# A first batch with its own order over eight banks, and low halves of weights from GpSimd

## What was changed

Batch 0 gets a table `FIRST` that names the bank of each of its units, over all eight banks (six rotating ones and the two accumulators, which batch 0 does not use otherwise). TensorE scores the first four units before it transposes the second query tile, and the order of the exponentials' scores, the maxima and batch 1's transposes is new. VectorE's row statistics of batch 1 move behind all maxima, the rotation of batch 1's second query tile and of its keys moves behind the first quotient, and `low_keys(1)`, which releases the stacking DMAs, moves behind the residual. ScalarE takes batch 0's queries before the weight halves and spreads the halves over the step. The low halves of the base matrix `w` and of the last matrix `b` no longer come from negation and an adding DMA; GpSimd subtracts them, in six 128x1024 operations at the end of its ANX step. `expand_f` lies in `spread` now, not in `probs1`. Functions that pass a bank (`maxima_of`, `high_queries`, `low_keys` and others) now look it up by batch; those lines are left out.

```diff
+FIRST = ([(0, "qkT", 2, 1), (0, "qkT", 0, 5)] + [(0, "scores", k, (0, 2, 3, 4)[k]) for k in range(4)] + [(0, "qkT", 1, 1)]
+         + [(0, "scores", 4 + k, (0, 5, 6, 7, 1, 2, 3, 4, 0, 5, 6, 7)[k]) for k in range(12)] + [(0, "maxT", 0, 1)]
+         + [(0, "st", k, (2, 3, 4, 1)[k]) for k in range(4)] + [(0, "maxT", 1, 0)]
+         + [(0, "st", 4 + k, (5, 6, 7, 2, 3, 4, 1, 0)[k]) for k in range(8)]
+         + [(0, "pv", 0, 6), (0, "pv", 1, 7), (1, "qkT", 0, 5), (0, "pv", 2, 2), (0, "pv", 3, 3), (0, "proj", 0, 2),
+            (1, "qkT", 1, 0), (0, "proj", 1, 3), (1, "qkT", 2, 1), (0, "yT", 0, 4), (0, "yT", 1, 5)])
+def first_held(b, kind, n):
+    at = FIRST.index((b, kind, n, FIRST_BANK[b, kind, n]))
+    for k in range(at - 1, -1, -1):
+        if FIRST[k][3] == FIRST[at][3]:
+            return FIRST[k][:3]
+    return None
...
 # TensorE, first_scores_T: the wait for the second shift moves behind three of the four products
-                    if t:
-                        wait(pe, "minus_ready", 0)
-                    if t == 0:
+                    if r == 0:
                         pe.wait_ge(S["first_shift"], 1)
+                    elif r == 1:
+                        wait(pe, "minus_ready", 0)
...
 # TensorE, NX and ANX
-                    for u in (2, 0, 1):
-                        qk_transposed(u)
+                    qk_transposed(2)
+                    qk_transposed(0)
...
-                    for r in range(3):
+                    first_scores(0)
+                    qk_transposed(1, 0)
+                    for r in range(1, 4):
                         first_scores(r)
                     first_maxima_transposed(0)
-                    first_scores(3)
                     first_scores_T(0)
...
                     qk_transposed(0)
-                    qk_transposed(1)
                     attend(2)
                     attend(3)
-                    qk_transposed(2)
                     pe.wait_ge(S["w_o_added"], 16)
                     project(0)
+                    qk_transposed(1)
                     project(1)
+                    qk_transposed(2)
...
 # ScalarE, NX
                     high_keys(1)
-                    for c in (0, 1):
-                        split_hi(c)
-                        minus_hi(c)
-                    high_queries(0, 2)
+                    high_queries(0, 2)
+                    split_hi(0)
+                    minus_hi(0)
+                    split_hi(1)
+                    high_queries(1, 3)
+                    minus_hi(1)
...
 # VectorE, ANX
-                    maxima_of(0, range(4, 8), True)
+                    maxima_of(0, range(4, HEADS), True)
                     row_statistics(1)
                     statistics(1)
-                    maxima_of(0, range(8, HEADS), True)
-                    for t in range(TILES):
-                        first_rotate_queries(1, t, 0)
-                        first_rotate_queries(1, t, 1)
+                    first_rotate_queries(1, 0, 0)
+                    first_rotate_queries(1, 0, 1)
...
                     inverse_sums(0, 1)
                     quotient(0, 1)
                     low_queries(1, 0)
-                    low_queries(1, 1)
-                    quotient_lo(0, 1)
-                    low_keys(1)
-                    residual(0)
+                    wait(dve, "quotient_ready", 0)
+                    first_rotate_keys(1)
+                    quotient_lo(0, 1)
+                    residual(0, None, True)     # low_queries(1, 1) inside, after the first tile's variance
+                    low_keys(1)
                     y_low(0, 0)
                     y_low(0, 1)
...
 # GpSimd, ANX (waits of TensorE: w_w_low 2 and w_b_low 4 in place of the DMAs')
-                    root(1)
-                    add_weights("a")
-                    add_weights("w")
+                    # root(1) between the two halves of the masks, add_weights("a") behind them
...
-                    add_weights("b")
+                    for c in range(6, 12):
+                        name, k = W_PIECES[c]
+                        pool.wait_ge(S[f"w_{name}_high"], k + 1)
+                        pool.tensor_tensor(w_part(w_lo, c), w_part(w_in, c), w_part(w_hi, c).bitcast(F32),
+                                           ALU.subtract).then_inc(S[f"w_{name}_low"], 1)
```

More of the change, by code:

```diff
@@ L84, in held_before @@
     return None
+FIRST = ([(0, "qkT", 2, 1), (0, "qkT", 0, 5)] + [(0, "scores", k, (0, 2, 3, 4)[k]) for k in range(4)] + [(0, "qkT", 1, 1)]
[4 more added lines that the diff above has]
+            (1, "qkT", 1, 0), (0, "proj", 1, 3), (1, "qkT", 2, 1), (0, "yT", 0, 4), (0, "yT", 1, 5)])
+FIRST_BANK = {(b, kind, n): k for b, kind, n, k in FIRST}
+def first_held(b, kind, n):
[4 more added lines that the diff above has]
+    return None
 def build(nc, a):
@@ L108, in build @@
             "p (j t) -> p j t", j=ROUTES)
-        expand_f = probs1[:, :, :, :].rearrange("p g k c -> p (g k c)")[:, 0:ROUTES * P]
         w_shape = {"o": (CHUNKS, DIM), "a": (CHUNKS, ADAPTERS * RANK), "w": (CHUNKS, DIM), "b": (ROUTES, DIM)}
@@ L174, in build @@
         spread = sb("spread", [ROUTES, SEQ], BF16)
+        expand_f = spread[:, :, :].rearrange("p j t -> p (j t)").bitcast(F32)
         ssqT = sb("ssqT", [SEQ])
@@ L198, in build, with bank @@
         acc = [ctx.enter_context(nc.psum_tensor(f"acc{t}", [P, 512], F32)) for t in range(TILES)]
-        def bank(kind, n):
+        def bank(kind, n, b=None):
+            if isinstance(b, int) and (b, kind, n) in FIRST_BANK:
+                return [*banks, *acc][FIRST_BANK[b, kind, n]]
             return banks[bank_of(kind, n)]
[L203 to L210, removed]
         PER = dict(
@@ L229, in build @@
         ONCE = ("const_loaded", "trig_loaded", "expand_loaded", "vectors_loaded", "gates_loaded", "w_hi_done",
-                *(f"w_{k}_{did}" for k in "oawb" for did in ("loaded", "high", "negated", "added")), "q_tables", "k_tables", "gated", "constants", "expand_ready", "fills", "first_maxima", "first_shift", "exponents")
+                *(f"w_{k}_{did}" for k in "oawb" for did in ("loaded", "high", "negated", "added", "low")), "q_tables", "k_tables", "gated", "constants", "expand_ready", "fills", "first_maxima", "first_shift", "exponents")
         S = {k: sem(k) for k in (*PER, *ONCE)}
@@ L410, in step, with take @@
             def step(i, here, before):
-                def take(kind, n, implied=None):
+                def take(kind, n, implied=None, b=0):
+                    if here in ("NX", "ANX"):
+                        held = first_held(b, kind, n)
+                        if held:
+                            batch, k, m = held
+                            if k == "maxT":
+                                pe.wait_ge(S["minus_ready" if m else "first_shift"], 1)
+                            else:
+                                name, count = READ[k](m)
+                                wait(pe, name, batch, count)
+                        return bank(kind, n, b)
                     held = held_before(kind, n, here, before)
@@ L459, in first_scores @@
                     wait(pe, "q_lo_ready", 0, t + 1)
-                    outs = [take("scores", u, "q_lo_ready") for u in units]
+                    outs = [take("scores", u) for u in units]
                     for k in range(2):
@@ L474, in first_maxima_transposed @@
                     wait(pe, "maxed", 0, HEADS * (t + 1))
-                    ps = take("ssq", 0) if t else take("maxT", 0)
+                    ps = take("maxT", t)
                     for c in range(GROUP):
@@ L483, in first_scores_T @@
                     toks = slice(t * P, (t + 1) * P)
-                    if t:
-                        wait(pe, "minus_ready", 0)
-                    outs = [exponent_bank(i, u) if u in (5, 6) else take("st", u) for u in units]
+                    outs = [take("st", u) for u in units]
                     for left, right in ((k_hi, q_hi), (k_hi, q_lo), (k_lo, q_hi)):
@@ L610, in chosen_sum, with qk_transposed @@
                                      ).then_inc(S["vsum_done"], 1)
-                def qk_transposed(u):
+                def qk_transposed(u, n=n):
                     if u < TILES:
@@ L616, in qk_transposed @@
                         wait(pe, "k_roped", n)
-                    ps = acc[1] if isinstance(n, int) and (n, u) == (0, 1) else take("qkT", u)
+                    ps = take("qkT", u, None, n)
                     for c in range(CHUNKS if u < TILES else TILES):
@@ L687, in step @@
                 if F:
-                    pe.wait_ge(S["w_w_added"], 16)
+                    pe.wait_ge(S["w_w_low"], 2)
                     base(0, 0, 4)
@@ L738, in step @@
                 if F:
-                    pe.wait_ge(S["w_b_added"], 16)
+                    pe.wait_ge(S["w_b_low"], 4)
                     delta_high(0)
@@ L772, in exponentials @@
                     wait(act, "st_done", i, u + 1)
```

(91 more changed lines are left out.)

## The computation

```python
# x: (8, 256, 512), ctx: (8, 256, 128); 16 query heads and 4 key/value heads of width 32
def block(x):
    h = layernorm(x)
    q = rope(rms_norm(h, q_norm_w));  k = rope(rms_norm(ctx, k_norm_w));  v = ctx
    attn = softmax(causal(q @ k.T * 32 ** -0.5))           # 4 query heads share a key head
    x = x + tanh(g_xattn) * ((attn @ v) @ w_out.T)
    h = layernorm(x)
    vecs = einsum('arh,bsh->bsar', A, h)                   # 64 adapters of rank 16
    routes = one_hot(top_k(norm(vecs, axis=-1), 4)).sum(-2) / 4
    v = einsum('bsa,bsar->bsr', routes, vecs)
    delta = einsum('bsa,ajr,bsr->bsj', routes, B, v)
    return x + tanh(g_ffn) * (h @ W.T + bias + delta)
```

## Where the time went without the edit

| What | Value |
|---|---|
| median of 3 runs | 476.12 us (476.1 to 476.97) |
| the profiled execution | 475.86 us, span 474.0 us |
| TensorE busy (matmul) | 429.8 us, 91% of the span |
| VectorE, ScalarE, GpSimd busy | 358.7, 172.9, 109.3 us |
| TensorE busy in 20 to 50 us | 5.11, 4.61, 8.53 us of each 10 us |
| TensorE busy in 60 to 80 us | 5.98, 7.42 us of each 10 us |
| granted clock in 60 to 90 us | 0.73, 0.93, 0.83 of full speed |
| chain that ended last, by engine | PE 83%, DVE 5%, DMA 4%, ACT 3%, SPq 3% |

### Its profile

The page is one execution under the profiler, slowest core; times in us unless marked ns, Lnnn a source line. Parts: engine busy times, 40 slices in busy tenths (PEclk is TensorE's granted clock), DMA queues, the critical chain, the costliest instruction groups (busy, mean ns, idle before and its releaser), DMA issues.

```text
span 474.0 us, 8715 instructions
## 1 busy us (share of the span) xinstructions
PE 429.8 (91%) x2785; PEld 333.6 (70%) x2785; DVE 358.7 (76%) x1120; ACT 172.9 (36%) x312; POOL 109.3 (23%) x121
## 2 busy tenths in 40 slices
PE   0356967999999999999999999999999999899997
PEld 0243466857896689748985789668974898568875
DVE  5578768788887888788888888788868873775062
ACT  1684553280146403460337103540246013610320
POOL 1265003040224032131114022402213112411200
PEclk9999979999999999999999999999999999999999
DMA  6999458511431055102521053104410251101001
GB/s 223 405 288 199 118 122 170 133 35 33 110 124 57 0 115 150 57 0 68 145 57 52 22 131 112 57 0 105 118 46 1 59 121 46 45 2 44 1 0 46
DMA packets 23894, 42.91 MB, mean 91 GB/s; under 512 B 4192, under 2 KB 11456, under 8 KB 23872
## 3 DMA queue, kind: packets, MB, share of 16 engines
q1 hardware_dynamic: 20096, 29.36, 22.5%
q0 software_dynamic: 1600, 6.29, 7.0%
q10 hardware_dynamic: 2176, 6.98, 3.8%
HBM read 24.54 MB, written 4.19 MB: 61 GB/s over the span
## 4 chain that ended last, share of the span: by engine, by line
PE 83%; DVE 5%; DMA 4%; ACT 3%; SPq 3%; issue 1%; DVEq 0%; ACTq 0%
PE acc L425 28%; PE bank L425 27%; PE bank L591 9%; PE bank L448 5%; PE bank L558 4%; DMA w_o_in<-in_weights 2%; PE bank L620 2%; PE bank L522 2%; ACT probs L773 2%; SPq L249 1%; PE bank L574 1%; SPq L254 1%; PE bank L436 1%; DMA k_stack<-k_lo 1%; DVE probs L1039 1%
## 5 line engine op out<-in xcount | busy, mean ns | idle before, releaser
L1039 DVE CUSTOM_DVE_ANT_0 probs<-bank,const 128x128 f32<-128x128 f32 (+1 forms) x256 | 75.9, 354 | 20.7 <-PE bank L448 15.2
L1343 POOL TENSOR_SCALAR_AFFINE_SELECT probs<-probs 128x512 f32<-128x512 f32 x64 | 46.9, 769 | 93.5 <-ACT probs L773 93.5
L773 ACT ACTIVATE probs<-bank 128x512 f32<-128x512 f32 x95 | 49.3, 606 | 33.9 <-PE bank L558 27.3
L1349 POOL TENSOR_TENSOR r_rms<-r_rms,minus_half 128x1 f32<-128x1 f32 x16 | 21.6, 1347 | 135.9 <-DVE r_rms L1154 135.9
L854 ACT ACTIVATE probs<-bank 128x512 f32<-128x512 f32 x32 | 19.1, 597 | 87.7 <-PE bank L425 87.6
L791 ACT CAST yT_hi<-bank 128x512 fp32r<-128x512 f32 x16 | 9.4, 587 | 99.7 <-PE bank L436 99.7
L425 PE MATMUL bank<-yT_hi,w_a_hi 128*128 128x256 f32 x256 | 42.4, 289 | 0.2 <-DVE maxima L1039 0.2
L425 PE MATMUL bank<-yT_hi,w_a_lo 128*128 128x256 f32 x256 | 41.9, 287 | 0.0
L425 PE MATMUL bank<-yT_lo,w_a_hi 128*128 128x256 f32 x256 | 41.8, 287 | 0.0
L425 PEld LDWEIGHTS bank<-yT_hi,w_a_hi 128*128 128x128 f32 x256 | 36.4, 196 | 0.5 <-DVE maxima L1039 0.4
L425 PEld LDWEIGHTS bank<-yT_lo,w_a_hi 128*128 128x128 f32 x256 | 36.1, 195 | 0.0
(11 more groups left out here) (163 smaller groups left out, 837.2 us busy)
## 6 DMA issues: line engine op xcount, KB each, us to landing
q_stack<-q_hi SPq DMA_DIRECT2D x56, 128.0 KB, 2.3
x_next<-in_x SPq DMA_DIRECT2D x8, 512.0 KB, 4.8
x_res<-in_x SPq DMA_DIRECT2D x8, 512.0 KB, 3.5
out<-x_out SPq DMA_DIRECT2D x16, 256.0 KB, 2.1
q_stack<-q_lo SPq DMA_DIRECT2D x28, 128.0 KB, 2.3
w_a_in<-in_weights ACTq DMA_DIRECT2D x1, 2048.0 KB, 14.1
w_b_in<-in_weights ACTq DMA_DIRECT2D x1, 2048.0 KB, 27.8
w_a_lo<-in_weights POOLq DMA_DIRECT2D x1, 2048.0 KB, 14.6
```

Source lines behind the costliest of these rows:

```text
L773: nc.scalar.activation(to, exponent_bank(i, u)[:, :], ACT.Exp).then_inc(S["exp_done"], 1)
L1039: dve.tensor_tensor_reduce(slot, ps[:, k * SEQ:k * SEQ + keys], mask[:, 2 * P - keys:2 * P], 1.0, LOWEST, ALU.add, ALU.max, to).then_inc(S ...
L1343: pool.affine_select(out=block_, in_=block_, compare_op=ALU.is_ge, fill=0.0, base=0, pattern=[[0, GROUP], [1, P]], channel_multiplier=-1). ...
L1349: pool.tensor_tensor(r_rms[:, t:t + 1], r_rms[:, t:t + 1], minus_half[:, 0:1], ALU.pow).then_inc(S["y_rooted"], 1)
```

## Measured

New time over old: 0.9867, so faster.

The changed kernel took 469.98 us (median of 4 runs, 469.63 to 471.15) against 476.5 us for the kernel before (median of 4, 476.1 to 476.97): a ratio of 0.9867, 95% interval 0.9846 to 0.9888. The profiled execution's span fell from 474.0 to 468.2 us.

What follows compares the result with a forecast made beforehand. TensorE bounds the kernel from the loop on, a serial chain ahead of it sets its start; of 10 us won at batch 0's last row some 7 remain at the copy of vecs, giving 469.0 us (465.0 to 473.5).

Steps and rivals of the forecast that it cites:

- The last row of batch 0: Last normalised row of batch 0, ahead of the loop: ends near 55.5 us instead of 65.34, 10 us earlier.
- The maxima: Batch 0's maxima on VectorE: end near 29.5 us, where they had ended at 38.44 us.
- the gain at the exponentials: Batch 0's exponentials, overlapping the later maxima: some 13 us won.
- what is given back behind them: Behind the exponentials, batch 1's rotations come back into the path behind the quotients: about 3 us lost.
- The stacking: Stacking DMAs ahead of the loop: start near 56 us, about 0.4 us after the last normalised row, instead of 59.30.
- 14.7 us of issues: Issuing of the stacking DMAs, from first to last transfer: 14.7 us, unchanged from the kernel before.
- the last landing: Last stacking transfer: 2 us instead of 5.98, since the last matrix's adding DMA no longer competes.
- the gain at the copy: Copy of vecs: ends near 73.3 us instead of 80.65, so some 7 of the 10 us remain.
- The subtractions: Six on GpSimd at about 2.9 us, 17.5 us together: end near 80 us, ahead of the products reading them.
- The strongest way to a slower kernel: Six VectorE stalls under GpSimd's operations on the path: 14.4 us against 7 won, about 483 us; chance of slower 0.06.

## Afterwards

### Why the prediction was right, and which terms were off

The forecast was 469.0 us, in a range of 465.0 to 473.5; measured were 469.98 us. Faster was right, and so was the size (6.5 us, 1.3%), but not all of its terms were.

**The main cause.** In the kernel before, the adding DMA for the last matrix was issued 1.0 us ahead of the last of the transfers that stack the second batch's queries and keys, and shared the DMA engines with it: that transfer took 5.98 us, and takes 1.85 us without the DMA. These 4.1 us are most of the 4.5 us by which the first copy of `vecs` in the loop, for which TensorE waits, comes earlier. Neither part of the change keeps that gain alone. With only GpSimd's subtractions put into the old kernel it took 476.24 us (ratio 1.0007, no gain). With the new order, the base matrix's subtractions and the adding DMA for the last matrix put back it took 482.27 us (12.3 us more than the changed kernel): the DMA was then issued at 68.28 us, with eight stacking issues still to come.

The new order lets VectorE and GpSimd come to the first loop step some 8 us sooner. GpSimd's subtractions run from 64.31 to 78.79 us, where in the old order they ran from 72.34 to 87.77 us, with the bias behind them. There they held VectorE's rotations (3.02 us, and 2.94 us under the bias, in place of 0.75 us) until TensorE waited for VectorE. The landing alone was worth 2.6 us (old order, DMA held back until the stacking had landed, 472.89 us), and the new order with the DMA held back in the same way nothing more (472.79 us). The subtractions of the last matrix are not the only way to the gain: with the DMA held back and the stacking released 3 to 4 us earlier, the new order took 470.10 us.

**The shared DMA engines.** Small transfers that land in 1.8 to 1.85 us alone took 3.72 to 5.98 us next to the adding DMA. The Trainium skill, "DMA: Bandwidth & Descriptors", section "Queues, rings and completion order", says that a DMA engine takes turns between the queues that have work, a whole packet at a time. The trace agrees in kind, but no run here shows the packets or the turns.

**The last row of batch 0, forecast 10 us earlier.** It came 7.05 us earlier (58.29 us). The maxima were sized well (29.1 us, forecast 29.5), and so was the gain at the exponentials (forecast some 13 us; their end moved by 13.7 us, from 49.60 to 35.93 us). The term that was wrong is what is given back behind them, forecast at about 3 us: it was 6.6 us. The forecast counted batch 1's rotations in the path, but no row there that takes longer than before. Instead a 128x2 operation of VectorE took 2.53 us under GpSimd's masks (the causal mask of the probabilities), where it took 0.17 us before, and three rows of the rotation behind it took 3.6 us for 2.3. The first output projection then waited 2.09 us for a bank that VectorE, late by now, had yet to read, and its twelve products took 4.6 us where the twelve of the second took 2.8 us: the granted clock was 0.71 in 40 to 50 us, and 1.00 before. The 128x2 operation in the kernel before, then the timelines of the changed kernel, VectorE's, GpSimd's and TensorE's:

```profile
31.34 0.17 DVE L930 TENSOR_SCALAR rms<-aggr 128x2 f32<-128x2 f32 x1
```

```profile
31.23 2.53 DVE L953 TENSOR_SCALAR rms<-aggr 128x2 f32<-128x2 f32 x1
```

```profile
30.97 2.76 POOL L1367 TENSOR_SCALAR_AFFINE_SELECT probs<-probs 128x512 f32<-128x512 f32 x4
```

```profile
47.37 1.85 PE L447 MATMUL bank<-w_o_hi,o_hi 128*128 128x512 f32 x4 [2.09 <-DVE scratch L1114]
49.03 1.91 PE L447 MATMUL bank<-w_o_lo,o_hi 128*128 128x512 f32 x4
```

The Trainium skill, "SBUF — State Buffer", section "SBUF: two separate sides", has GpSimd and VectorE share one pair of ports, which the first to start locks for its whole instruction when VectorE's runs in a two-port mode or reads two operands from SBUF. The trace agrees in kind: VectorE's operation ends at 33.76 us, with the masks (33.73 us), though these are four instructions in a row and not one.

**The stacking, forecast to start near 56 us.** It started at 58.69 us, for the same reason, since its release had been moved behind that row. What the forecast added to it, 14.7 us of issues and 2 us for the last landing, held (14.58 and 1.85 us). So at the copy of `vecs` 4.5 us were left and not the 7 forecast.

**What the forecast did not have: the clock.** TensorE's next 24 products took 2.86 us, and 4.35 us before: another 1.3 us by the time the maxima are transposed (8.79 us after the scores resume, 10.11 before). 4.5 and 1.3 make the 5.8 us by which the span fell. That the time came within 1 us of the forecast is partly luck: the gain at the copy was put too high by 2.5 us, and these 1.3 us were left out.

**The subtractions, forecast to end near 80 us and harmless.** They ended at 78.79 us (2.4 us each, forecast 2.9). In the changed kernel VectorE was held three times, twice under them and once under the bias (2.04, 3.80 and 2.31 us on rows that take 0.15 to 0.76 us otherwise). That cost nothing by the end: TensorE waited for the copy of `vecs` until 76.18 us, and from there to the transpose of the maxima never for VectorE. The strongest way to a slower kernel in the forecast, that six such holds lie on the path, did not come about, but the holds were the next limit: with the stacking released earlier the copy of `vecs` came 3.14 us sooner and the kernel gained nothing (469.73 us); with the last matrix's four subtractions replaced by the adding DMA, held back, as well, the transpose of the maxima began at 80.57 us and not at 85.00.

**Left open.** The new order with the base matrix's low halves by DMA too was not run, and neither was an order in which the last matrix's low halves meet no transfer and no VectorE work at all. The new order was run only as a whole, so which of its moves matter is not shown.

### What to carry to other kernels

A preparation that is off the path still needs a place: here, as a DMA it lengthened small transfers on the path, and as GpSimd arithmetic it held VectorE. Look for what each placement runs into, in the stretch where it will then run, and not where it runs now. Where an edit moves a wait earlier and the end does not move, look for a second limit at the same time, and take that away in a further run before judging the first.

### What the runs showed of the hardware beyond what was expected

- A large adding DMA did not only delay small transfers that had been issued: the sync queue's issues themselves grew from 0.59 us to 1.54, 2.49, 2.79 and 2.43 us when it came into the midst of them.
- VectorE's maxima, which read a PSUM bank and a mask, kept their 0.42 us (128x256) while GpSimd subtracted; the rotations, with SBUF operands, were held: a pair that takes 0.76 us undisturbed took up to 4.98 us.
